# Turning finished attention values in steps of their own, the maxima's turn at the end of its step, and a pair's rows in two transfers

## The edit

The turns of finished values of the first four chunks of an entry move from steps 5, 13, 17 and 25 to steps 10, 16, 22 and 28, and there from behind the fourth score to behind the second; VectorE's normalisation of them moves from behind the step's reductions to behind the second of them. The turn of the maxima moves from behind the second score of its step to behind the fourth, and ScalarE's copy of it from between the exponentials to behind them. The rows of a pair go in two transfers of two rows, not four of one. The other four chunks stay as they are.

```diff
+LAST_TURNS = max(turn_step(p, i) for p in range(NP) for i in range(4))
+
+
+def y_beside_turns(n):
+    return CHUNK_END[n] + 1 <= LAST_TURNS
+
+
 def y_step(n):
+    if y_beside_turns(n):
+        return NS * CHUNKS[n][0] + (16 if CHUNKS[n][1] else 10)
     return CHUNK_END[n] + 1
...
-    x_t_in0=16, x_t_in1=16, ctx_in=64, x_in=16, rows_in0=64 * NG, rows_in1=64 * NG,
+    x_t_in0=16, x_t_in1=16, ctx_in=64, x_in=16, rows_in0=32 * NG, rows_in1=32 * NG,
...
             for hh in range(2):
-                for r in range(2):
-                    q0 = 16 * hh + 8 * r
-                    row = SLOT * hh + MROW + r
-                    sp.dma_start(qkt(q, p, 0)[row:row + 1, :].bitcast(F32), max_rows[q0:q0 + 8, p % 2, :].bitcast(F32)).then_inc(S[f"rows_in{p % 2}"], 16)
+                row = SLOT * hh + MROW
+                sp.dma_start(qkt(q, p, 0)[row:row + 2, :].bitcast(F32), max_rows[16 * hh:16 * hh + 16, p % 2, :].bitcast(F32)).then_inc(S[f"rows_in{p % 2}"], 16)
...
-                    if kind == "rows" and j == 1 and rows_step(i) == s:
+                    if kind == "rows" and j == 3 and rows_step(i) == s:
                         rows(q, i)
-                    if kind == "y" and j == 3 and y_step(i) == s:
+                    if kind == "y" and j == (1 if y_beside_turns(i) else 3) and y_step(i) == s:
                         y_turn(q, i)
...
-                if kind == "rows" and rows_step(i) == s:
-                    rows_evac(q, i)
             if 0 <= s < LAST:
                 exps(q, s, (2, 3))
+            for p in range(NP):
+                if rows_step(p) == s:
+                    rows_evac(q, p)
...
                     if max_step(p, u) == s:
                         reduce_unit(q, p, u)
+                        for n in range(2 * NG):
+                            if y_beside_turns(n) and y_step(n) == s and u % 4 == 1:
+                                y_norm(q, n)
...
-                if y_step(n) == s:
+                if y_step(n) == s and not y_beside_turns(n):
                     y_norm(q, n)
```

More of the change, by code:

```diff
@@ L101, in rows_step @@
     return pair_base(p) - 2
+LAST_TURNS = max(turn_step(p, i) for p in range(NP) for i in range(4))
+def y_beside_turns(n):
+    return CHUNK_END[n] + 1 <= LAST_TURNS
 def y_step(n):
+    if y_beside_turns(n):
+        return NS * CHUNKS[n][0] + (16 if CHUNKS[n][1] else 10)
     return CHUNK_END[n] + 1
+assert not any(turn_step(p, i) == y_step(n) for p in range(NP) for i in range(4) for n in range(2 * NG))
+assert all(CHUNK_END[n] < y_step(n) for n in range(2 * NG)) and all(y_step(n) <= CHUNK_END[n + 1] for n in range(2 * NG - 1))
 FIRST_STEP = stage_step(0)
@@ L695, in score @@
             if s % NS == 0 and j == 0:
-                wait(pe, q, "rows_in0", 64 * (g + 1))
-                wait(pe, q, "rows_in1", 64 * (g + 1))
+                wait(pe, q, "rows_in0", 32 * (g + 1))
+                wait(pe, q, "rows_in1", 32 * (g + 1))
             q0 = max(0, kb - 4 * c) * P
@@ L1037, in rows_evac @@
             if p >= 2:
-                wait(act, q, f"rows_in{p % 2}", 64 * (p // 2))
+                wait(act, q, f"rows_in{p % 2}", 32 * (p // 2))
             evac_round(q, ("rows", p, 0), max_rows[:, p % 2], "rows_evac", 32, P)
```

## The computation

```python
# self-attention, per batch entry
q, k, v = split(x @ w_qkv)                      # 16 heads of 16
q = q * cos + rotate_half(q) * sin              # k likewise
att = softmax(where(causal, q @ k.T * scale, min))
x = layernorm(x + (att @ v) @ w_proj)
# cross-attention to the context, 77 keys
x = layernorm(x + xattn(x, ctx, mask) @ Wo.T + bo)
# feed-forward
h = silu(x @ w1.T * s1) * (x @ w2.T * s2)
h = gelu(h @ h1.T * t1)
h = gelu(h @ h2.T * t2)
x = layernorm(x + h @ w3.T * s3)
```

## The kernel as it stood

| | |
|---|---|
| median of 3 runs | 866.71 us (866.63 to 867.25) |
| profiled execution: its own time, its span | 867.16 us, 865.4 us |
| granted TensorE clock, mean | 0.974 |
| TensorE matmul busy | 803.2 us (93%) |
| VectorE busy | 479.6 us (55%) |
| ScalarE busy | 376.2 us (43%) |
| GpSimd busy | 321.4 us (37%) |
| chain that ended last | TensorE 77%, VectorE 10%, ScalarE 8% |

### Profiler output for the unedited kernel

The page is one execution under the profiler, slowest core; times in us unless marked ns, Lnnn a source line. Parts: engine busy times, 40 slices in busy tenths (PEclk is TensorE's granted clock), DMA queues, the critical chain, the costliest instruction groups (busy, mean ns, idle before and its releaser), DMA issues.

```text
span 865.4 us, 14094 instructions
## 1 busy us (share of the span) xinstructions
PE 803.2 (93%) x5044; PEld 542.1 (63%) x5044; DVE 479.6 (55%) x1257; ACT 376.2 (43%) x768; POOL 321.4 (37%) x585
## 2 busy tenths in 40 slices
PE   8879988898998999999999888989899899999996
PEld 4544444346776777877777634433577678887886
DVE  3797878536675542155444888871477661125113
ACT  0686776773444211223212377767544432113110
POOL 6313325245312543445332424323631143335433
PEclk9957999999999999999999999999999999999999
DMA  9900534430000232434332035510000000000000
GB/s 274 411 29 33 195 119 147 149 131 1 2 2 25 73 122 74 145 116 141 109 123 73 26 123 182 227 58 2 2 1 2 2 2 1 0 7 20 1 1 26
DMA packets 24712, 68.70 MB, mean 79 GB/s; under 512 B 4449, under 2 KB 11873, under 8 KB 24417
## 3 DMA queue, kind: packets, MB, share of 16 engines
q1 hardware_dynamic: 24640, 67.77, 22.4%
HBM read 65.40 MB, written 13.63 MB: 91 GB/s over the span
## 4 chain that ended last, share of the span: by engine, by line
PE 77%; DVE 10%; ACT 8%; issue 3%; POOL 2%; POOLq 0%; ACTq 0%; DVEq 0%
PE bank_pair L906 27%; PE bank_pair L729 7%; PE bank_pair L894 6%; PE bank_pair L711 6%; ACT prob_s L1048 5%; PE bank_pair L824 4%; PE bank_pair L615 3%; PE bank_pair L761 3%; PE bank_pair L675 3%; DVE bank_pair L1236 3%; PE bank_pair L659 3%; DVE max_raw L1234 3%; PE bank_pair L836 2%; PE bank_pair L903 2%; PE bank_pair L813 2%
## 5 line engine op out<-in xcount | busy, mean ns | idle before, releaser
L1539 POOL TENSOR_TENSOR hid_lo_s<-act_raw_s,hid_hi_s 128x512 fp32r<-128x512 f32 x96 | 124.5, 1298 | 175.4 <-DVE hid_hi_s L1383 136.4
L1048 ACT ACTIVATE prob_s<-bank_pair 128x512 f32<-128x512 f32 (+3 forms) x384 | 163.6, 505 | 57.0 <-PE bank_pair L711 56.5
L1236 DVE CUSTOM_DVE_ANT_0 bank_pair<-bank_pair,causal_bf 128x128 f32<-128x128 f32 (+3 forms) x256 | 120.2, 515 | 43.9 <-PE bank_pair L675 43.5
L675 PE MATMUL bank_pair<-k_t_s,q_t_s 64*128 64x512 f32 (+3 forms) x384 | 120.5, 439 | 3.2 <-DVE max_raw L1234 2.1
L711 PE MATMUL bank_pair<-q_t_s,k_t_s 64*128 64x512 f32 (+3 forms) x384 | 114.5, 409 | 8.4 <-ACT prob_s L1048 4.6
L1500 POOL TENSOR_SCALAR_AFFINE_SELECT prob_s<-prob_s 128x128 f32<-128x128 f32 x256 | 72.0, 295 | 132.1 <-ACT prob_s L1048 129.1
L1383 DVE CAST hid_hi_s<-act_raw_s 128x512 fp32r<-128x512 f32 x64 | 35.9, 565 | 144.8 <-ACT act_raw_s L1115 144.2
L1115 ACT ACTIVATE act_raw_s<-bank_pair,scales 128x512 f32<-128x512 f32 x64 | 42.9, 688 | 160.2 <-PE bank_pair L906 160.2
L711 PEld LDWEIGHTS bank_pair<-q_t_s,k_t_s 64*128 64x128 f32 x384 | 55.7, 190 | 90.5 <-ACT prob_s L1048 69.0
L906 PE MATMUL bank_pair<-hid_hi_s,home_s 128*128 128x512 f32 x256 | 99.8, 390 | 0.8 <-POOL hid_lo_s L1539 0.8
L906 PE MATMUL bank_pair<-hid_lo_s,home_s 128*128 128x512 f32 x256 | 99.6, 389 | 0.0
(11 more groups left out here) (157 smaller groups left out, 1422.3 us busy)
## 6 DMA issues: line engine op xcount, KB each, us to landing
ring_s<-scratch SPq DMA_DIRECT2D x34, 512.0 KB, 3.3
home_s<-scratch SPq DMA_DIRECT2D x22, 512.0 KB, 6.0
checked_s<-in_w_ffn SPq DMA_DIRECT2D x2, 3584.0 KB, 18.2
scratch<-in_w_ffn SPq DMA_DIRECT2D x2, 2560.0 KB, 10.1
ring_moved_s<-scratch SPq DMA_DIRECT2D x10, 512.0 KB, 3.3
checked_s<-in_w_ffn SPq DMA_DIRECT2D x1, 4096.0 KB, 32.4
x_t_s<-in_x_t SPq DMA_DIRECT2D x4, 512.0 KB, 4.2
x_tok_s<-in_x SPq DMA_DIRECT2D x2, 1024.0 KB, 9.1
```

The source lines that it names most:

```text
L675: mm(out[:, 0:k1 - k0], qkt(q, p, 0)[r, P * qt:P * (qt + 1)], qkt(q, p, 1)[r, k0:k1], start=True, stop=True).then_inc(S["max_mm"], 1)
L1048: act.activation(prob[q][4 * (s % 2) + j][:, 0:n], score_bank(s, j)[:, 0:n], ACT.Exp, scale=SCALE).then_inc(S["exp_done"], 1)
L1236: dve.tensor_tensor_reduce(out=out[:, 0:left], in0=out[:, 0:left], in1=L["causal_bf"][:, CHUNK - left:CHUNK], scale=1.0, scalar=NEG, op0=A ...
L1539: pt(dst[1][:, m], act_raw[q][r % 3][:], dst[0][:, m].bitcast(F32), ALU.subtract).then_inc(S["f_lo"], 1)
```

## Timing with the edit

The kernel now needs 1.6% less time.

The kernel after takes 856.80 us (median of 4 runs, 855.27 to 856.90), the one before 866.98 us (median of 4); the ratio of their executions is 0.984, with a 95% interval of 0.980 to 0.988. The two medians alone divide to 0.988, 10.2 us apart; the kernel before spreads more than the kernel after (one of its four executions took 874.17 us, the others 866.63 to 867.25), and the ratio stands for a larger gain, some 14 us. The profiled executions span 865.4 us before and 855.2 us after.

The account below looks back on a forecast made before the run. TensorE, the fuller side of its loop with ScalarE, was taken as the bound: 0.7 of 17.0 us of waits, 11.9 us, less 3 us for VectorE, net 8.9 us from 866.7, gives 858 us, range 850 to 864.

Parts of the forecast that it names:

- What bounds the stretches: Two attention stretches: TensorE and ScalarE loop, TensorE fuller (busy 105.0 of 115, 106.3 of 120 us), lacking mostly short waits.
- The finished values' turn: Sharing a step with a staged-pair turn, it waits for ScalarE's bank: 4.0 us in 8 places, 0.7 counted back.
- VectorE's price: In the new steps, normalisation between maxima reductions holds up the next maxima products' banks: 0.5 us in 6 steps, 3 us.
- The maxima's turn: Early in its step, it waits for GpSimd's split of maxima: 13.0 us in 14 places, 0.7 counted back.
- The transfers: A pair's rows, four transfers to two: off the path, two steps or more of slack before the scores; given nothing.
- The clock: Gaps between 28 and 80 us or in second attention stretch: low clock some 20 us longer, near 869 us; slower 0.06.

## Looking back

### Why the prediction came out right in time and wrong in its terms

The prediction said 858 us, with 850 to 864, and the kernel takes 856.80 us. Its sum was 11.9 us given back from 17.0 us of TensorE's waits, less 3 us for VectorE, and nothing for the transfers. The result is near, but three of its terms were mis-sized and one reason was wrong. That the sum landed is in part luck: the turns of finished values gave far more than their term, the maxima's turn less, and the clock took something.

- **What bounds the stretches: right.** TensorE and ScalarE hold each other in a loop, and short waits of TensorE made the steps longer. With the change the waits before the two kinds of turn fell from 17.0 to 1.5 us and the time by 10.2 us. That is the main cause, and by the step times it divides in two parts of like size. With only the turns of finished values moved the kernel took 0.9934 of the time before (0.9905 to 0.9963; step times: 5.3 us); with only the maxima's turn moved and the transfers joined, 0.988 (0.9827 to 0.9933; step times: 6.3 us).
- **The finished values' turn: a term too small.** It was sized by its wait, 4.0 us in 8 places, and with VectorE's 3 us against it netted to about nothing; it gave 5.3 us net by the step times. But the turn itself, 0.63 us, also stood between the step's last score and the values, while ScalarE ran dry (1.31 us idle before the next exponential). Taking it out shortened four steps by 3.9 us an entry, about twice its waits there. In the new steps, where ScalarE has no turn of a staged pair to empty, it costs 1.1 us an entry with its normalisation.
- **VectorE's price: mechanism right, a little over.** Normalising between two reductions, behind the staging copies, was to cost 3 us. The new steps and the ones behind them grew by 2.2 us over both entries. In step 11, with only the finished values' turns moved, the second product for the maxima started 0.54 us behind the first, held by VectorE's later reduction, where the two ran together before. With the turn behind the fourth score and the normalisation at the step's end that delay went, but the turn's own 0.6 us was added to the step instead: the ratio was 0.9941 beside 0.9934, which the runs do not tell apart.
- **The maxima's turn: a term too large.** 13.0 us of waits at 0.7 were to give 9.1 us. With the turn late and the transfers joined, without the other part of the change, the steps gave 6.3 us, 1.8 us of it before step 0. The waits did fall to 1.5 us, but the six steps of an entry became only 0.3 to 0.4 us shorter, at about 0.8 us of wait each. In step 9 the fourth score now waits 0.33 us for the first exponential to free its bank, and the turn's 0.28 us still stands in front of the values:

```profile
94.72 1.64 ACT L1060 ACTIVATE prob_s<-bank_pair 128x384 f32<-128x384 f32 x4 [0.30 <-PE bank_pair L723]
...
95.26 0.44 PE L723 MATMUL bank_pair<-q_t_s,k_t_s 64*128 64x384 f32 x1 [0.33 <-ACT prob_s L1060]
...
95.63 0.28 PE L694 MATMUL bank_pair<-ident,max_split 128*32 128x128 f32 x1
...
95.85 1.06 PE L741 MATMUL bank_pair<-prob_s,v_sb_s 128*32 128x512 f32 x8
```

- **The transfers: wrong.** They were called off the path, with two steps or more of slack, counted in steps. In time, the steps ahead of step 36 are short (1.3 and 1.8 us at steps 34 and 35 before), and already in the kernel before the first score of step 36 waited 0.3 us for the rows. Joined alone, the transfers changed nothing that the runs show (0.9994, 0.9970 to 1.0019). And moving the maxima's turn and its copy makes the rows later still. In step 33 the turn starts 0.77 us into the step in both places, but ScalarE's copy, put behind the exponentials, starts at 2.03 us for 1.29, and the transfers with it. Moved alone, turn and copy made step 35 0.9 us longer and the kernel no faster (0.9988, 0.9954 to 1.0022). With everything but the joined transfers, step 35 took 2.74 us for 1.5, and from step 4 on each entry 3.1 us more; the kernel took 859.59 to 862.01 us, with the joined transfers 855.27 to 856.90. So the joined transfers are what lets the late turn pay in full; that it gives nothing at all without them is not shown where the finished values' turns are moved too (0.988, 0.983 to 0.993, with the late turn and four transfers, beside 0.9934, 0.9905 to 0.9963, without the late turn). The Trainium skill, "DMA: Bandwidth & Descriptors", section "Rules for kernel authors", advises to coalesce many small transfers into one. The trace agrees in direction: two of 8 KB did the work of four of 4 KB with 1.2 us less between first issue and score.
- **The clock: named as a risk, and it took a little.** The second attention stretch began at the low level in both profiled executions. In the kernel before it lasted about 3.4 us, and there was a stretch as long in steps 37 and 38:

```profile
489.50:493.30 3.80, 3.58 (x14) 2.17 (x14) 3.14 (x10) 2.24 (x5) 1.63 (x5) 0.55 0.20 69
592.00:595.50 3.50, 3.50 (x17) 1.37 (x16) 0.68 (x2) 1.14 (x3) 1.17 (x4) 0.52 0.02 5
```

  In the kernel after it lasted some 10 us, and the same later steps (581.5 to 586.1 us there) ran at the full level:

```profile
483.00:493.50 10.50, 9.86 (x40) 5.08 (x40) 7.28 (x20) 5.77 (x12) 4.14 (x14) 0.51 0.12 39
577.00:590.00 13.00, 12.12 (x95) 5.20 (x91) 2.06 (x4) 9.91 (x31) 7.23 (x27) 1.00 0.01 3
```

  The later stretch, gone after the change, gave 1.5 us. The longer one at the start took 2.7 us more, and step 2 of the first entry 0.8 us: 2.0 us against the change. Without them the steps give 12.5 us.

### What to carry to other kernels

Size a turn or a copy that stands between a step's scores and its values by its wait and its own time together, if the engine behind it runs dry meanwhile; where the same loop has another wait close behind, as that for ScalarE's bank here, much less than the wait comes back (the six steps that held the maxima's turn lost 4.8 us of waits an entry and became 2.1 us shorter). Count slack ahead of a transfer in microseconds of the steps that really follow, not in steps, above all where they are short, and look at every operation that moves along with the one you mean to move: here it was the copy, not the turn, that made the transfers late. When a part alone gives nothing, try it together with the one that it pushes against: here the late turn and the joined transfers gave 0.9988 and 0.9994 alone and 0.988 together.

### What was not expected of the hardware

A wait of 1.4 us in TensorE's stream was followed by more lost time than itself. In the two kernels that had it before the first score of step 36 (the maxima's turn late, four transfers), TensorE was granted the low level, 1.2 GHz, close behind it in all four entries, for 3.4 to 6.8 us, and step 37 took 4.7 to 4.9 us for 3.4. With a wait of 0.3 us there (the kernel before, and the two with only the finished values' turns moved) it came in two of six entries, and in those with two transfers, at 0.2 us or none, in one of six. A wait of 0.9 us before step 24 was not followed by it. The low level also came with no such wait near: with the maxima's turn moved alone, it was granted from 150.8 to 154.2 us, in step 29 of the first entry, which took 4.84 us for 3.67. Identical executions of the kernel before differed by 9 us, 866.4 to 875.5, with the mean granted clock between 0.976 and 0.963. Why the clock falls at one place and not at another was not settled here.
